# Early-fusion kernel: nine of twelve int16 roundings put on VectorE, and all places of blocks set anew

## What was changed

Items 3 to 11 are rounded on VectorE, in the same block as their maximum and reciprocal, with the same operation; GpSimd keeps items 0 to 2. Fifteen instructions change engine: twelve of 128 rows, three of 77. A second part of the diff sets nearly every place in the tables anew. Among them, on TensorE: the products of item 3 go from place 1010 to 865, those of item 4 from 1018 to 1012; the local part and mix of item 6 from 1011 to 1013 to 945 to 948. `WARM_AT` goes from 1046 to 1032, with the loop now ending at 1040, so seven warming products enter the program between mix 10 (1028) and mix 11 (1033).

```diff
--- before.py
+++ after.py
@@ -25,58 +25,59 @@
 STEP = 16
 
 GROUP_AT = dict(
-    stats=(2, 7, 12, 22, 30, 39, 49, 57),
-    rstd=(0, 4, 8, 13, 21, 31, 39, 44),
-    norm=(5, 13, 21, 32, 45, 56, 70, 76),
-    turn=(225, 369, 417, 561, 740, 817, 1009, 1017),
-    move=(7, 16, 25, 36, 51, 61, 74, 79),
-    hidden=(257, 385, 498, 611, 757, 881, 1014, 1020),
-    relu=(10, 20, 37, 39, 64, 68, 78, 82),
-    sums=(10, 16, 26, 31, 42, 50, 60, 63),
-    gates=(-1, 402, -1, 626, -1, 913, -1, 1022),
-    sigmoid=(-1, 22, -1, 43, -1, 69, -1, 84),
-    gated=(-1, 10, -1, 23, -1, 40, -1, 53),
-    high=(24, 26, 48, 49, 71, 72, 88, 89),
-    low=(18, 21, 35, 38, 55, 56, 67, 71),
-    mid=(8, 18, 30, 38, 62, 67, 75, 86),
-    tap0=(9, 14, 23, 29, 47, 52),
-    tap2=(11, 15, 33, 34, 48, 53),
+    stats=(2, 7, 13, 23, 30, 41, 51, 59),
+    rstd=(0, 5, 8, 15, 22, 32, 39, 41),
+    norm=(5, 14, 21, 36, 48, 60, 73, 80),
+    turn=(225, 353, 466, 593, 710, 817, 1009, 1017),
+    move=(7, 17, 27, 39, 53, 65, 77, 83),
+    hidden=(273, 401, 497, 625, 753, 866, 1014, 1018),
+    relu=(11, 20, 32, 43, 58, 67, 81, 86),
+    sums=(9, 16, 24, 33, 43, 50, 61, 65),
+    gates=(-1, 417, -1, 641, -1, 881, -1, 1021),
+    sigmoid=(-1, 22, -1, 45, -1, 69, -1, 88),
+    gated=(-1, 10, -1, 24, -1, 38, -1, 48),
+    high=(24, 25, 49, 50, 70, 71, 90, 91),
+    low=(18, 19, 36, 37, 53, 58, 68, 69),
+    mid=(13, 18, 35, 41, 61, 66, 78, 87),
+    tap0=(10, 14, 27, 31, 46, 49),
+    tap2=(11, 15, 29, 32, 47, 52),
     chip_high0=(-1, 1, 4),
     chip_high1=(-1, 2, 6),
     chip_low0=(-1, 1, 5),
-    chip_low1=(-1, 3, 6),
-    cast=(-1, -1, -1, 1, 3, 7, 14, 20),
-    negate0=(-1, -1, -1, 9, 15, 27, 44, 50),
-    add0=(-1, -1, -1, 5, 9, 12, 22, 30),
-    negate1=(-1, -1, -1, 12, 23, 31, 46, 54),
-    add1=(-1, -1, -1, 6, 11, 15, 24, 34),
+    chip_low1=(-1, 3, 8),
+    cast=(-1, -1, -1, 1, 3, 7, 13, 21),
+    negate0=(-1, -1, -1, 9, 15, 26, 44, 51),
+    add0=(-1, -1, -1, 4, 9, 12, 23, 31),
+    negate1=(-1, -1, -1, 10, 23, 33, 46, 62),
+    add1=(-1, -1, -1, 6, 11, 16, 26, 36),
 )
 
 ITEM_AT = dict(
-    put=(-1, -1, 35, -1, -1, 59, -1, -1, 81, -1, -1, 93),
-    conv=(403, 449, 609, 737, 753, 833, 1011, 1015, 1021, 1025, 1030, 1035),
-    conv1=(401, 481, -1, 738, 756, -1, 1012, 1016, -1, 1027, 1032, -1),
-    mix=(450, 497, 610, 739, 758, 834, 1013, 1019, 1023, 1029, 1034, 1039),
-    stats=(20, 24, 28, 37, 41, 45, 59, 62, 64, 69, 74, 77),
-    rstd=(16, 25, 26, 36, 38, 42, 47, 51, 55, 58, 67, 70),
-    centre=(28, 34, 41, 53, 57, 65, 77, 83, 90, 92, 97, 101),
-    keep=(29, 33, 40, 52, 58, 63, 80, 91, 94, 95, 100, 103),
-    scale=(25, 27, 36, 40, 44, 54, 61, 65, 70, 72, 75, 79),
-    round=(17, 18, 28, 33, 37, 43, 50, 54, 60, 61, 64, 68),
-    lscale=(19, 27, 29, 41, 46, 49, 52, 59, 62, 66, 69, 71),
-    turn=(625, 657, 755, 835, 929, 1024, 1026, 1031, 1037, 1038, 1040, 1044),
-    ints=(42, 47, 55, 66, 73, 85, 87, 96, 98, 99, 102, 104),
-    product=(641, 754, 836, 1010, 1018, 1028, 1033, 1036, 1041, 1042, 1043, 1045),
-    out=(32, 43, 46, 58, 66, 68, 73, 76, 78, 80, 81, 82),
-    fin=(32, 35, 45, 48, 56, 57, 63, 65),
+    put=(-1, -1, 34, -1, -1, 57, -1, -1, 76, -1, -1, 89),
+    conv=(449, 467, 561, 705, 706, 785, 946, 977, 1013, 1016, 1024, 1029),
+    conv1=(418, 468, -1, 657, 708, -1, 945, 947, -1, 1020, 1023, -1),
+    mix=(465, 469, 577, 709, 711, 786, 948, 1010, 1015, 1025, 1028, 1033),
+    stats=(20, 21, 28, 38, 40, 44, 55, 60, 62, 71, 73, 78),
+    rstd=(17, 18, 25, 33, 40, 43, 46, 50, 51, 52, 56, 60),
+    centre=(28, 30, 40, 52, 56, 68, 74, 82, 85, 94, 97, 101),
+    keep=(29, 31, 42, 54, 55, 64, 75, 84, 95, 99, 102, 104),
+    scale=(22, 26, 35, 42, 48, 57, 64, 66, 67, 74, 76, 80),
+    round=(14, 20, 29),
+    lscale=(19, 27, 28, 35, 42, 44, 49, 54, 55, 58, 61, 62),
+    turn=(562, 642, 754, 818, 882, 1011, 1022, 1027, 1030, 1034, 1037, 1039),
+    ints=(37, 47, 59, 63, 72, 79, 92, 93, 96, 98, 100, 103),
+    product=(626, 707, 801, 865, 1012, 1019, 1026, 1031, 1035, 1036, 1038, 1040),
+    out=(34, 39, 45, 54, 63, 70, 72, 75, 77, 79, 81, 82),
+    fin=(30, 34, 37, 45, 47, 53, 57, 59),
 )
 
-TXT_AT = dict(turn=337, hidden=370, gates=372, stats=4, uv=13, norm=11, move=14, relu=17, sigmoid=19, rstd=2)
-RHS_AT = dict(turn=371, low=0, round=8, out=17, fold=19, fold_low=51, high=0, fold_high=60)
+TXT_AT = dict(turn=289, hidden=321, gates=385, stats=4, uv=12, norm=8, move=12, relu=16, sigmoid=19, rstd=2)
+RHS_AT = dict(turn=419, low=0, round=6, out=17, fold=25, fold_low=56, high=0, fold_high=38)
 DIAG_AT = 3
-WARM_AT = {1046: 7}
+WARM_AT = {1032: 7}
 
 FIN_ON_DVE = 8
+ROUND_ON_DVE = 3
 ACC_TWO = 7
 PLAIN = (0,)
 CHIP = (1, 2)
@@ -501,6 +502,8 @@
                     nc.gpsimd.tensor_tensor(lscale[0:rows, j, 0:nt], amax[0:rows, j, 0:nt], rstd2[0:rows, j, 0:nt],
                                             ALU.mult).then_inc(lscale_ready, 1)
                 for j in items(place, "round"):
+                    if j >= ROUND_ON_DVE:
+                        continue
                     _, _, nt, rows = item(j)
                     pool.wait_ge(qmul_ready, j + 1)
                     if j >= 2:
@@ -857,7 +860,18 @@
                     dve.wait_ge(xc_ready, j + 1)
                     then_wait(nc.vector.tensor_reduce(a, xc[0:rows, j % 4, 0:nt, :], AX_X, ALU.max,
                                                       apply_absolute_value=True))
-                    nc.vector.reciprocal(qm, a).then_inc(qmul_ready, 1)
+                    if j < ROUND_ON_DVE:
+                        nc.vector.reciprocal(qm, a).then_inc(qmul_ready, 1)
+                        continue
+                    last = nc.vector.reciprocal(qm, a)
+                    last.then_inc(qmul_ready, 1)
+                    dve.wait_ge(qmul_ready, j + 1)
+                    dve.wait_ge(qt_done, j - 1)
+                    dve.wait_ge(v_ready, j)
+                    for t in range(nt):
+                        last = nc.vector.tensor_scalar(v[0:rows, j % 2, t, :], xc[0:rows, j % 4, t, 0:D],
+                                                       qmul[0:rows, j, t:t + 1], INT8_MAX, ALU.mult, ALU.mult)
+                    last.then_inc(v_ready, 1)
                 for g in groups(place, "sums"):
                     b, half = divmod(g, HALVES)
                     dve.wait_ge(uvg_done, g + 1)
```

## The computation

```python
h = einsum('bhid,oi,od->bho', x, weighted_sum, weight)   # x: 4 x 512 x 256 x 4
h = concatenate([h, txt], axis=1)                        # 4 x 589 x 256
n = layernorm(h)
gate = sigmoid(relu(n @ gate_w1 + b1) @ gate_w2 + b2)    # the attention part
glob = gate * (n @ U_w) * cumsum(n @ V_w, axis=1)
h = h + conv3(n, conv_w) + glob @ out_w + out_b          # conv3: 3 taps along the tokens
n = layernorm(h)                                         # the int8 part:
s = maximum(max(abs(n), axis=2), 1e-12) / 127
q = clip(round(n / s), -127, 127)                        # this rounding is what is moved
h = h + (q @ q_rhs) * s * s_rhs
```

## Baseline

| | |
|---|---|
| Time, median of 2 runs | 100.15 us (99.25 to 101.05) |
| Profiled execution: its time, its span | 99.55 us, 97.7 us |
| TensorE (PE) busy | 88.9 us, 91% of the span |
| VectorE (DVE) busy | 79.5 us, 81% |
| ScalarE (ACT) busy | 75.9 us, 78% |
| GpSimd (POOL) busy | 61.2 us, 63% |
| Granted TensorE clock | 9 tenths or more in all 40 slices |

### Its profile

One profiled execution on the slowest core, in us unless ns is written; L12 is line 12 of the kernel. 1 busy time (PEld: TensorE's weight loads), 2 busy tenths in 40 slices (PEclk: granted clock), 3 DMA queues, 4 the chain that ended last, 5 costly groups with the idle time before them and its releaser, 6 DMA issues.

```text
span 97.7 us, 2079 instructions
## 1 busy us (share of the span) xinstructions
PE 88.9 (91%) x668; PEld 81.9 (84%) x668; DVE 79.5 (81%) x217; ACT 75.9 (78%) x151; POOL 61.2 (63%) x105
## 2 busy tenths in 40 slices
PE   5999999999999999989999999999997989992860
PEld 5978899998958999979899999999995667981850
DVE  4376769999379986993999999799999999996680
ACT  1418757879998999996899999994869899957610
POOL 3000018983392253797499969996938959995950
PEclk9999999999999999999999999999999999999999
DMA  1999994699999999898999999891000130122065
GB/s 51 288 297 387 289 306 158 166 369 288 194 181 169 310 233 191 141 240 230 236 270 273 218 203 205 150 226 43 0 0 0 39 104 10 52 87 102 5 223 163
DMA packets 8137, 17.35 MB, mean 177 GB/s; under 512 B 855, under 2 KB 4799, under 8 KB 8127
## 3 DMA queue, kind: packets, MB, share of 16 engines
q0 software_dynamic: 2880, 10.49, 47.8%
q1 hardware_dynamic: 4815, 6.47, 20.2%
q10 hardware_dynamic: 432, 0.27, 1.1%
HBM read 14.81 MB, written 2.41 MB: 176 GB/s over the span
## 4 chain that ended last, share of the span: by engine, by line
PE 46%; ACT 13%; DMA 13%; DVE 9%; issue 8%; POOL 7%; POOLq 0%; ACTq 0%; DVEq 0%
DMA x_low<-x_dram 9%; PE h_ps L939 8%; PE h_ps L955 6%; PE h_ps L959 6%; PE h_ps L957 6%; DMA x_high<-x_dram 4%; PE uvg_ps L1021 4%; ACT glob L648 3%; ACT xc L673 2%; POOL rstd L435 2%; PE acc_ps L1115 2%; DVE convT L828 2%; ACT tmp L571 2%; POOL v L509 2%; PE uvg_ps L1108 2%
## 5 line engine op out<-in xcount | busy, mean ns | idle before, releaser
L955 PE MATMUL h_ps<-w_high,x_high 128*128 128x256 f32 x112 | 33.9, 303 | 0.4 <-DMA x_low<-x_dram 0.4
L959 PE MATMUL h_ps<-w_high,x_low 128*128 128x256 f32 x112 | 31.3, 279 | 0.0
L957 PE MATMUL h_ps<-w_low,x_high 128*128 128x256 f32 x112 | 31.2, 279 | 0.0
L435 POOL TENSOR_TENSOR rstd<-mv,exponent 128x2 f32<-128x2 f32 (+2 forms) x21 | 17.6, 863 | 16.0 <-DVE mv L748 15.8
L955 PEld LDWEIGHTS h_ps<-w_high,x_high 128*128 128x128 f32 x112 | 21.1, 188 | 1.7 <-issue 1.4
L957 PEld LDWEIGHTS h_ps<-w_low,x_high 128*128 128x128 f32 x112 | 21.1, 189 | 0.2
L959 PEld LDWEIGHTS h_ps<-w_high,x_low 128*128 128x128 f32 x112 | 21.1, 188 | 0.0
L745 DVE BATCH_NORM_STATS2 stats<-h_ps 128x6 f32<-128x256 f32 (+1 forms) x36 | 13.8, 421 | 6.4 <-PE h_ps L959 2.4
L828 DVE SCALAR_TENSOR_TENSOR convT<-xnT,conv_minus,convT 128x255 f32<-128x255 f32 (+1 forms) x24 | 12.6, 576 | 0.1
L470 POOL DMA_DIRECT2D x_low<-x_dram x10 | 9.1, 914 | 5.6 <-ACT x_low L564 5.2
L509 POOL TENSOR_SCALAR v<-xc,qmul 128x256 int16<-128x256 f32 (+1 forms) x20 | 11.6, 627 | 1.5 <-DVE qmul L860 1.4
(11 more groups left out here) (119 smaller groups left out, 187.8 us busy)
## 6 DMA issues: line engine op xcount, KB each, us to landing
x_high<-x_dram POOLq DMA_DIRECT2D x10, 512.0 KB, 6.1
x_low<-x_dram POOLq DMA_DIRECT2D x10, 512.0 KB, 7.6
x_sb<-x_dram SPq DMA_DIRECT2D x4, 512.0 KB, 8.4
out_dram<-fin SPq DMA_DIRECT2D x8, 256.0 KB
x_sb<-x_dram SPq DMA_DIRECT2D x3, 256.0 KB, 4.1
par_sb<-par_dram SPq DMA_DIRECT2D x1, 325.0 KB, 7.7
txt_sb<-txt_dram SPq DMA_DIRECT2D x1, 308.0 KB
out_dram<-fin SPq DMA_DIRECT2D x4, 77.0 KB
```

What stands on the lines that cost most here:

```text
L435: nc.gpsimd.tensor_tensor(out_ap, var_ap, exponent[0:out_ap.shape[0], 0:out_ap.shape[1]], ALU.pow).then_inc(done, 1)
L955: nc.tensor.matmul(h_of(g)[:, t, :], x_high[:, ring(g), kc, at], w_high[:, kc, :], start=(kc == 0 and t == 0), stop=False, skip_group_chec ...
L957: nc.tensor.matmul(h_of(g)[:, t, :], x_high[:, ring(g), kc, at], w_low[:, kc, :], start=False, stop=False, skip_group_check=True)
L959: last = nc.tensor.matmul(h_of(g)[:, t, :], x_low[:, ring(g), kc, at], w_high[:, kc, :], start=False, stop=(kc == KC - 1), skip_group_chec ...
```

## Expected

TensorE was taken to bound the kernel up to about 70 us, no engine alone behind that. 100.15 - 0.6 - 1.0 + 1.5 gave 100.0 us; 99.7 was taken since the profiled execution was at 99.55, range 97.2 to 102.2.

## Timing with the edit

Slower: a run takes 1.9% more time than it did.

The changed kernel took 101.86 us (median of 11 runs, 101.25 to 102.55), the kernel before 100.9 us in the same comparison (10 runs): ratio 1.0188, 95% interval 1.0136 to 1.0241. It is slower, by close to 2%. (Some executions of every kernel here are disturbed and some per cent longer; the ratios compare the undisturbed ones alone, so they are not the quotients of the medians beside them.) The forecast was 99.7 us, a little faster than the 100.15 us of before.

The account below looks back on a forecast made before the run.

Parts of the forecast that it names:

- TensorE bounds the kernel up to about 70 us, no engine alone behind it: Whole kernel: TensorE busy 10.00 of 10 us from 60 to 70; VectorE fullest from 70 to 76, ScalarE from 80 to 85.
- VectorE gains 5.3 us, at 350 ns a rounding, and GpSimd loses 8.9: Behind 60 us: fifteen moved roundings add about 15 x 0.35 = 5.3 us to VectorE and take 8.9 us off GpSimd.
- An item's latency shrinks by about 0.25 us, and two or three items bring 0.5 to 0.75 us: Final chain: reciprocal's end to rounding's end, 1.02 us for item 10, shortens by 0.25 us; two or three items save 0.5 to 0.75.
- GpSimd's scales and outputs no longer queue behind roundings, about 1 us: On GpSimd: with the roundings moved away, scales and outputs stop queuing behind them, an estimated gain of 1 us.
- About 1.5 us by which VectorE's added work delays its statistics and maxima: Behind 70 us: VectorE's added work delays its statistics and maxima, a cost of about 1.5 us.
- The warming products fall into a wait: On TensorE: the warming products should fall into a wait; no separate size was given.
- The other side: Tail: work pulled ahead of the first product's end empties it while GpSimd is free; near 97.5 us, over 2% faster, chance 0.29.

## Afterwards

### Why the prediction was wrong

The measured time, 101.86 us, lay in the range of 97.2 to 102.2 us, but the direction was missed: a time 0.5% below the kernel before was forecast, and the change made it 1.9% slower. The main cause is the rounding's work on VectorE, through which the last chain now runs without a gap, and the larger part of it is that a GpSimd addition running at the same time holds VectorE's rounding up. With all roundings back on GpSimd and the new places kept, the kernel took 100.59 us, ratio 1.0022 (0.9968 to 1.0076) to the kernel before. With the roundings on VectorE but GpSimd's last two additions made to wait for them, it took 100.7 us, ratio 1.0075 (1.0025 to 1.0125). So of the step from 1.0022 to 1.0188, that from 1.0075 to 1.0188, about 1.1 us, is the hold-up at the end. The intervals of these two do not touch, and in the traces the last output starts 1.46 us earlier with the two additions made short. The rest, about 0.5 us from 1.0022 to 1.0075, would be the added work net of what it saved, but these two intervals overlap widely, so it is not shown to be more than nothing.

Point by point:

- *TensorE bounds the kernel up to about 70 us, no engine alone behind it.* Held for the kernel before. After the change it was no longer so: VectorE was busy 4.83 of 5 us from 85 to 90 and 6.65 of 7.7 us from 90 to 97.7, and the chain of the last items ran through it alone from 84.60 to 95.66 us.
- *VectorE gains 5.3 us, at 350 ns a rounding, and GpSimd loses 8.9.* Busy time rose from 79.5 to 84.8 us, 5.3 us, and GpSimd's fell by 8.1. But the size was right by luck: the median was 353 ns, the mean of the 128-row ones 494 with one at 1367, so that the roundings were busy 5.4 + 1.1 = 6.5 us, while VectorE's other work came out 1.2 us shorter. (Not quite all fifteen lay behind 60 us in the kernel before: the first began at 59.58.)
- *An item's latency shrinks by about 0.25 us, and two or three items bring 0.5 to 0.75 us.* This step failed. From the start of the reciprocal to the end of the rounding, item 10 took 1.19 us before and 1.15 after, and item 9 took 1.33 us before and 1.83 after. The step took 350 ns from an operation on the weights, and did not ask what GpSimd would be doing at that moment. Its two output additions, 1.27 and 1.30 us long, lay exactly there; made short, or put behind the roundings, they left 0.62 us for a pair of roundings in place of 1.63 and 0.95. Item 10's latency was then 0.81 us, so the step holds only where no addition runs beside the rounding.
- *GpSimd's scales and outputs no longer queue behind roundings, about 1 us.* This step failed too, in that the relief did not reach the end. The queue was real: with the new places and the roundings on GpSimd, the last chain ran through GpSimd's roundings, additions and reciprocal square roots up to 94.3 us. With the roundings on VectorE it ran through VectorE instead, and GpSimd, with 8 us less to do, waited: its idle time ahead of the reciprocal square roots rose from 16.0 us in the kernel before to 20.8, all of it for VectorE's statistics.
- *About 1.5 us by which VectorE's added work delays its statistics and maxima.* The mechanism was right, but it had no term for the hold-up, which was the larger part. As a net of everything the move did in the new places, 1.7 us (1.0188 against 1.0022) was measured, with no gain left over against it. With the move alone in the old places the cost was larger still, 104.75 us at the median (4 runs, 102.66 to 105.27): VectorE was full from 70 to 78 us, and in the profiled execution, the longest of the four, TensorE was idle for 1.4 of the 4 us behind 74, and its granted clock then fell to 0.63 from 78 to 82 us. There the last pairs of roundings met no addition and took 0.61 us, so the hold-up at the end is not the price of the move by itself; the new places brought the additions and the roundings together.
- *The warming products fall into a wait.* Held: without them the kernel was not faster (102.71 us, ratio 1.0237, interval 1.0118 to 1.0356), and TensorE waited 2.19 us for item 9's rounding in their place.
- *The other side: pulling an item ahead of the end of the first product empties the tail, 97.5 us.* It did not come. The last first-product matmul started at 73.14 us instead of 71.84. Whether the work put in front of it is the reason is not shown, since it started at 72.82 us with the move alone in the old places, and anywhere from 72.52 to 73.38 in three executions with the same work up to there. With the roundings left on GpSimd these places neither gained nor lost; they are worth something only as a repair of the move.

The Trainium skill, page "SBUF — State Buffer", section "Who interferes with whom", states that GpSimd shares one read and one write port of SBUF with VectorE as an exclusive lock held for a whole instruction, and that `tensor_scalar` in a two-port mode takes it. The traces agree for GpSimd's additions: of the pair of roundings that began 0.05 us behind an addition of 1.27 us, the first took 1367 ns and so ended 0.15 us behind the addition, and the second took its usual time. In the two other pairs of the changed kernel that began inside an addition the first rounding, 669 and 693 ns long, ended 0.15 us behind it as well; that is waiting for the other's end, and no sharing. They do not agree for GpSimd's reciprocal square roots of 128 x 2 elements: a rounding of VectorE that ran wholly inside one of them, begun earlier, kept its usual 0.35 us, so what ran on GpSimd counted and not its recorded length. From the trace of the move alone, VectorE's row and GpSimd's:

```profile
88.32 0.35 DVE L872 TENSOR_SCALAR v<-xc,qmul 77x256 int16<-77x256 f32 x1
...
87.88 0.83 POOL L436 TENSOR_TENSOR rstd<-mv,exponent 128x2 f32<-128x2 f32 x1
```

The page "VectorE: DVE Perf Modes" of the Trainium skill, section "The perf-mode tier table", puts a float32 `tensor_scalar` in SBUF at twice the base rate. The runs agree: 256 columns took 341 ns and 16 columns 220 ns at the shortest, 0.50 ns for each column more, while VectorE's maxima took 672 ns for 514 columns and 406 for 257 in the mean, 1.04 ns for each. That it is this port and no other was not tried by itself here.

What stays open: whether the remaining 0.5 us is real, and how it divides between VectorE's work ahead of 85 us and behind it. With the roundings of items 3 to 8 cut to 16 columns, which took 0.8 us off these roundings, the ratio was 1.0111 (1.0049 to 1.0172), which points at some of it lying ahead but does not settle it: in its trace only 0.30 us was gained between the last first-product matmul and the rounding of item 9.

### What to carry to other kernels

Before moving work to another engine, look at the last stage and at the receiving engine there: VectorE with 1.4 us idle in 21 was no place for 5.3 us, and relieving GpSimd gave nothing back once the last chain ran through VectorE. Take the price of a VectorE operation that may lock out GpSimd, or be locked out, from the moment at which it will run, not from a quiet stretch: here 0.62 us became 1.63 us. If both engines must work there, order them with a wait: here it gave back about 1.1 of 1.9 us.

### What the runs showed of the hardware

- A `tensor_scalar` of VectorE from float32 to int16 in SBUF, 128 x 256, takes 341 to 354 ns alone, and 1367 ns when it meets a GpSimd `tensor_tensor` of 128 x 512 that started just ahead of it. The maxima of 128 x 514 beside such additions took 0.67 to 0.68 us, no more than the 0.65 to 0.69 us elsewhere.
- The hold-up works in the other direction too, and was there before the change: two roundings of GpSimd beside four `scalar_tensor_tensor` of VectorE with two SBUF inputs took 2.65 us, against 0.93 us elsewhere, while VectorE's four took 1.65 us. GpSimd's began 0.19 us ahead of the four and was held up all the same. Beside `scalar_tensor_tensor` with an input in PSUM GpSimd's roundings kept their 0.47 to 0.48 us each. From the trace of the kernel before, the row of VectorE and that of GpSimd:

```profile
63.36 1.65 DVE L828 SCALAR_TENSOR_TENSOR convT<-xnT,conv_minus,convT 128x255 f32<-128x255 f32 x4
...
63.17 2.65 POOL L509 TENSOR_SCALAR v<-xc,qmul 128x256 int16<-128x256 f32 x2
```

- A small instruction of GpSimd did not hold VectorE up: a rounding of 77 x 256 inside a reciprocal square root of 128 x 2 of 0.83 us took 0.35 us.
- Most of a short rounding is fixed cost: 220 ns for 16 columns and 341 ns for 256.
